# LN1's statistics at slot 4 of VectorE's program, and the clearing of the opening's buffers behind those of the second batch

## The chip, the cores and the metric

The kernel runs on one core of a Trainium2 chip. What counts is the device time of one execution in microseconds (us). Within a core TensorE (PE; PEld is its weight load), VectorE (DVE), ScalarE (ACT), GpSimd (POOL) and SyncE (SP, which here only issues DMAs) each run a program of their own, in its order, and wait for one another through semaphores.

## The reference

32 batches of 256 tokens, 128 features, float32. `ln` is a layer norm without weights:

```
n   = ln(x)
qkv = einsum('bsm,qhkm->qbhsk', n, w_qkv)          # 16 heads of 8
att = softmax(causal(q k^T / sqrt(8))) v           # [b, h, s, 8]
x1  = x + ln(concat_heads(att) @ w_o^T)
g   = sigmoid(ln(x1) @ Wq^T @ routers^T)           # 255 gates of a binary tree of depth 8
p   = products of g and 1-g along each path        # 256 leaves
out = x1 + ln((p @ leaf_values) @ Wout_w^T + Wout_b)
```

The first `ln` is LN1 below, the one on the attention's output LN2, that of x1 LN3, the last LN4.

## The kernel before

**Steps and slots.** All programs are written out by the same two loops (`for st in steps(): for slot in range(SLOTS)`): 41 steps of 12 slots. Each piece of work on a batch has a time T, and is done for batch b in step b + T // 12, slot T % 12. So in a settled step some nine batches are in flight, and the order within a slot is that of the `if`s in the code. Step s does LN1's statistics of batch s, which stand in slot 1 (`T_LN1_STATS` = 1).

**LN1.** VectorE takes `bn_stats` of both halves of xin (`stats_of`, L660) early in the slot and `bn_aggr` (`aggregate`, L666) late in it, behind the reduction that the slot holds. POOL's `rstd_of` follows with four operations one behind the other: vare (L399), rstd (L402), mr (L406), nmr (L409). ScalarE normalizes in slot 7 (xn, L500), TensorE transposes xn in slot 9 (L898) and multiplies by the weights of Q and K in slot 11. xin was loaded ten slots before its statistics.

**Q and K in three bf16 parts.** VectorE subtracts the first part in slot 0 of the next step (rest, L702), ScalarE makes the second, VectorE subtracts it in slot 2 (parts, L708; "LOW" below). SP spills the parts to DRAM in slot 4 (L340) and from slot 7 on stacks them into kd and qs with twelve DMAs (L360, L363).

**Scores.** Ten units n = 0..9 of a batch run through two passes. In the first TensorE makes masked scores in the smax banks and VectorE takes row maxima (L740 for n = 0, 1, 5, 6; L745 and L748 for 2, 3, 7, 8; L752 for 4, 9). n = 0, 1, 2, 3, 4 lie in slots 4 to 8, n = 5, 6 in slots 10, 11, n = 7, 8, 9 in slots 0, 1, 2 of the next step. A unit's scores wait until the unit two before it is reduced. Slot 2 ends with the split of the maxima (four small operations, L766 to L773; "the split"), whose parts TensorE transposes in slot 5 (L920; "M" below). ScalarE copies them (mrows) and SP puts them beside qs (L347) for the second pass, in which ScalarE takes the exponentials (L612). pvps (L795, slots 2, 5, 8, 11) multiplies them by the values.

**Behind the attention.** Slot 4: TensorE transposes the sums (L928), VectorE takes the reciprocals (L718) early in the slot and, behind n = 0's reduction, the product onorm (L780). TensorE transposes onorm in slot 6 (L936) and multiplies by w_o in slot 8; ScalarE squares the result (L483), POOL makes LN2's rstd, ScalarE yn (L489) in slot 10, POOL adds x1 (L428), and VectorE takes LN3's statistics of x1 in slot 11. The tree's levels (L676 to L688) lie in slots 8 to 11. LN4's sums come from ScalarE.

**POOL's order.** Slot 0 has the last addition (L442), slot 1 LN1's four operations, slot 8 LN2's, slot 9 x1, slot 10 LN4's, slot 11 LN3's.

**The opening.** In step 1, behind LOW, VectorE clears vaug and centres one weight (`set_buffers`). In step 2, behind LOW, it centres the others (`centre_weights`), for which it waits for TensorE's products of weights.

Of the kernel before, what the change touches and what calls it, by code (L numbers as in the profile page):

```python
# [57 lines left out]
SLOTS = 12  # L58
# [3 lines left out]


T_LOAD = -9
T_LN1_STATS, T_LN1_NORM = 1, 7
J_XT = 9
J_QK, T_QK_REST, T_QK_MID, T_QK_LOW, T_SPILL, T_STACK = 11, 12, 13, 14, 16, 19
J_V = 27
# [92 lines left out]
def sandwich_kernel(nc, x, w_qkv, w_o, Wq, routers, leaf_keys, leaf_values, Wout_w, Wout_b, out):  # L161
# [3 lines left out]
    with ExitStack() as ctx:  # L165
# [450 lines left out]
        def _(dve):  # L616
# [17 lines left out]
            def set_buffers():  # L634
                for i in range(2, 4):
                    nc.vector.memset(vaug[i][:, :, :, :], 0.0).then_inc(vset, 1)
                dve.wait_ge(vset, 5)
                for i in range(4):
                    for ab in range(2):
                        last = nc.vector.memset(vaug[i][64 - 64 * ab:128 - 64 * ab, :, :, 16 * ab + DK:16 * ab + DK + 1], 1.0)  # L640
                last.then_inc(buffers_set, 1)
                dve.wait_ge(w_loaded, 112)
                centre(wqc[:, :], wraw[:, W_FQ, :], 128)
# [46 lines left out]
            for st in steps():  # L690
                for slot in range(SLOTS):
# [14 lines left out]
                    if b:  # L706
                        dve.wait_ge(mid_ready, b.count(1, 1))
                        nc.vector.tensor_tensor(parts[b.two][:, 2::3, :], rest[b.two][:, :, :],  # L708
                                                parts[b.two][:, 1::3, :], ALU.subtract).then_inc(lo_ready, 1)
                    if st.number == 1 and slot == T_QK_LOW % SLOTS:  # L710
                        set_buffers()
                    if st.number == 2 and slot == T_QK_LOW % SLOTS:
                        centre_weights()
# [335 lines left out]
```

## Time and profile before

| | |
|---|---|
| median of 3 runs | 536.78 us (536.24 to 541.24) |
| profiled execution, time | 538.25 us |
| profiled execution, span (first to last instruction) | 536.4 us |
| mean granted TensorE clock | 0.97 |
| busy: PE, ACT, DVE, POOL | 87%, 82%, 76%, 36% |

A busy share is an average over stages with different limits. The chain of waits is followed back from the last instruction, at each step to what released it. Starts are microseconds from the span's start, and the instruction behind one on its engine can start before the first has ended, so the cost of an instruction in a row of them is the distance of two starts.

### The profile page before, as it was taken

The numbers are of one execution on the slowest core, as the hardware profiler recorded it, in microseconds if no ns is written. First come the engines' busy times: TensorE is split into PE (matmuls) and PEld (weight loads), VectorE is DVE, ScalarE is ACT, GpSimd is POOL, SyncE is SP. The second block draws the span as 40 slices with busy tenths as digits, with TensorE's granted clock in tenths as the row PEclk, the third lists the DMA queues.
The fourth block names the chain that finished last, engine by engine and source line by source line (L and its number), as shares of the span: only waits on it lengthen the run. The fifth ranks groups of instructions, "written<-read, shape, count | busy, mean of one in ns | idle before, by whom it ended". The sixth has DMA issues, their size and how long they took to land.

```text
span 536.4 us, 23649 instructions
## 1 busy us (share of the span) xinstructions
PE 468.5 (87%) x9075; PEld 320.4 (60%) x9075; DVE 405.7 (76%) x1468; ACT 440.9 (82%) x1226; POOL 195.5 (36%) x402
## 2 busy tenths in 40 slices
PE   2567789999999999999999999999999999999953
PEld 1344456666666666666666666666666666666633
DVE  1757778888888888888888888888888888886231
ACT  2414788899999999999999999999999999988863
POOL 7201232434333444434343334444343433233352
PEclk9967999999999999999999999999999999999995
DMA  2233333333333333333333333332333333320001
GB/s 78 87 111 99 116 97 98 94 110 102 101 100 99 104 111 91 107 98 105 111 99 106 101 99 103 111 111 83 101 106 109 103 99 93 90 65 13 12 11 29
DMA packets 59586, 49.11 MB, mean 92 GB/s; under 512 B 11090, under 2 KB 53330, under 8 KB 59474
## 3 DMA queue, kind: packets, MB, share of 16 engines
q1 hardware_dynamic: 58480, 47.14, 30.0%
q8 instruction: 72, 1.18, 0.9%
q10 hardware_dynamic: 994, 0.46, 0.3%
q14 instruction: 40, 0.33, 0.2%
HBM read 30.02 MB, written 16.78 MB: 87 GB/s over the span
## 4 chain that ended last, share of the span: by engine, by line
PE 49%; DVE 29%; issue 8%; SPq 6%; ACT 3%; DMA 3%; ACTq 1%; POOL 1%; DVEq 0%; POOLq 0%
PE misc L795 16%; PE smax L795 13%; PE pvps L795 8%; DVE mx L740 5%; DVE rest L702 3%; DVE mx L752 3%; PE sexp L795 3%; DVE parts L708 3%; SPq L360 3%; PE misc L965 2%; SPq L363 2%; DVE stats L660 2%; DMA qs<-spill 2%; PE misc L936 2%; DVE mv L666 2%
## 5 line engine op out<-in xcount | busy, mean ns | idle before, releaser
L612 ACT ACTIVATE probs<-sexp 128x512 f32<-128x512 f32 x320 | 192.7, 606 | 16.1 <-PE sexp L795 10.9
L795 PE MATMUL smax<-kd,qs 48*64 48x256 bf16 (+3 forms) x2048 | 125.0, 233 | 0.0
L795 PE MATMUL sexp<-qs,kd 51*64 51x256 bf16 (+3 forms) x2048 | 123.2, 231 | 0.0
L740 DVE TENSOR_REDUCE mx<-smax 128x2 f32<-128x512 f32 x128 | 86.1, 674 | 24.1 <-PE smax L795 23.8
L745 DVE TENSOR_REDUCE mx<-smax 128x2 f32<-128x384 f32 x128 | 70.3, 549 | 44.3 <-PE smax L795 44.3
L795 PE MATMUL smax<-mask,identb 64*64 64x256 bf16 (+1 forms) x640 | 88.5, 273 | 13.1 <-DMA qs<-spill 7.0
L795 PE MATMUL pvps<-probs,vaug 128*32 128x256 f32 (+3 forms) x2048 | 96.1, 305 | 0.0
L402 POOL TENSOR_TENSOR rstd<-vare,neghalf 128x2 f32<-128x2 f32 x128 | 89.8, 701 | 10.0
L795 PE MATMUL sexp<-identb,mask 64*64 64x256 bf16 (+1 forms) x640 | 87.6, 270 | 0.8 <-ACT probs L612 0.7
L795 PEld LDWEIGHTS smax<-kd,qs 48*64 48x64 bf16 x2048 | 87.2, 109 | 0.3
L795 PEld LDWEIGHTS sexp<-qs,kd 51*64 51x64 bf16 x2048 | 85.8, 107 | 0.0
L399 POOL TENSOR_TENSOR vare<-msq,eps 128x2 f32<-128x2 f32 x64 | 12.6, 197 | 193.5 <-ACT square L483 193.5
L795 PEld LDWEIGHTS smax<-mask,identb 64*64 64x64 bf16 x640 | 34.5, 104 | 67.6 <-DVE mx L740 21.5
L795 PEld LDWEIGHTS pvps<-probs,vaug 128*32 128x32 f32 x2048 | 50.8, 109 | 22.7 <-issue 7.0
L399 POOL TENSOR_TENSOR vare<-mv,eps 128x2 f32<-128x2 f32 x64 | 26.7, 417 | 100.6 <-DVE mv L666 100.5
L752 DVE TENSOR_REDUCE mx<-smax 128x4 f32<-128x512 f32 x64 | 43.9, 686 | 5.9 <-PE smax L795 5.8
L795 PE MATMUL misc<-xT,wqk 128*128 128x256 f32 x128 | 39.8, 437 | 2.5 <-ACT xT L448 2.5
L682 DVE SCALAR_TENSOR_TENSOR tree<-u,tree 128x4 f32<-128x4 f32 (+2 forms) x192 | 38.9, 203 | 3.6
L686 DVE SCALAR_TENSOR_TENSOR tree<-u,tree 128x4 f32<-128x4 f32 (+2 forms) x192 | 38.2, 199 | 0.0
L483 ACT ACTIVATE square<-misc 128x128 f32<-128x128 f32 x128 | 33.9, 275 | 4.4 <-PE misc L795 4.4
L795 PE MATMUL misc<-wg,x1T 128*128 128x256 f32 x128 | 36.5, 408 | 0.0
L795 PEld LDWEIGHTS sexp<-identb,mask 64*64 64x64 bf16 x640 | 34.3, 104 | 3.3 <-ACT probs L612 2.1
(110 smaller groups left out, 963.4 us busy)
## 6 DMA issues: line engine op xcount, KB each, us to landing
spill<-parts SPq DMA_DIRECT2D x32, 384.0 KB, 2.8
kd<-spill SPq DMA_DIRECT2D x64, 96.0 KB
qs<-spill SPq DMA_DIRECT2D x64, 96.0 KB
xin<-in_L_attn_x_dram SPq DMA_DIRECT2D x32, 128.0 KB, 2.5
kd<-spill SPq DMA_DIRECT2D x64, 64.0 KB
qs<-spill SPq DMA_DIRECT2D x64, 64.0 KB
out_dram<-outb SPq DMA_DIRECT2D x32, 128.0 KB, 1.9
kd<-spill SPq DMA_DIRECT2D x64, 32.0 KB
```

What stands on the lines that cost most here:

```text
L360: sp.dma_start(kd[b.four][rows, :, :].rearrange("p h t -> p (h t)"), rows_of[ab, :, 3 + part:4 + part, :].broadcast_to([DK, n, PAIRS * 256 ...
L399: nc.gpsimd.tensor_tensor(vare[k][two][:, :], variance, eps[:, :], ALU.add).then_inc(step, 1)
L402: nc.gpsimd.tensor_tensor(rstd[k][two][:, :], vare[k][two][:, :], neghalf[:, :], ALU.pow).then_inc(step, 1)
L483: nc.scalar.activation(square[:, k // 2, b.two, t, :], src[:, 128 * t:128 * t + 128], ACT.Square, scale=float(D) ** -0.5, accum_out=msq[k] ...
L612: nc.scalar.activation(probs[b.two][:, n, :], sexp[n % 2][:, :], ACT.Exp, scale=float(DK) ** -0.5).then_inc(exp_done, 1)
L682: nc.vector.scalar_tensor_tensor(out=L[:, :, 2 * n:4 * n:2], in0=U[:, :, n - 1:2 * n - 1], scalar=1.0, in1=L[:, :, n:2 * n], op0=ALU.subtr ...
L686: nc.vector.scalar_tensor_tensor(out=dst, in0=U[:, :, n - 1:2 * n - 1], scalar=1.0, in1=L[:, :, n:2 * n], op0=ALU.add, op1=ALU.mult).then_ ...
L702: nc.vector.tensor_tensor(rest[b.two][:, :, :], misc[J_QK % MISC_BANKS][:, :].rearrange("p (a n) -> p a n", a=2), parts[b.two][:, 0::3, :] ...
L740: nc.vector.tensor_reduce(mx[b.two][:, first:first + 2, 3], S.rearrange("p (h t) -> p h t", h=2), AX_X, ALU.max).then_inc(max_done, 1)
L745: nc.vector.tensor_reduce(mx[b.two][:, first:first + 2, 2], S.rearrange("p (h t) -> p h t", h=2)[:, :, 0:192], AX_X, ALU.max)
L752: nc.vector.tensor_reduce(mx[b.two][:, first:first + 4, 1], S.rearrange("p (h t) -> p h t", h=4), AX_X, ALU.max).then_inc(max_done, 1)
L795: return nc.tensor.matmul(dst, lhsT, rhs, start=start, stop=stop, skip_group_check=True)
```

## The change

`T_LN1_STATS` goes from 1 to 4. It sets three places: on VectorE both `stats_of(0)` and `aggregate(0)` leave slot 1 for slot 4 (the first now stands ahead of the reciprocals and n = 0's reduction, the second between that reduction and onorm); on POOL `rstd_of(0)` goes to slot 4, as do the three clearings of kd in step 0, and with no other work in slots 1 to 4 its order stays what it is. On VectorE `set_buffers` goes from behind LOW in slot 2 to slot 5 of step 1, which now is behind the second batch's statistics; LOW of the first batch comes ahead of these. No instruction and no DMA is added or taken away.

```diff
-T_LN1_STATS, T_LN1_NORM = 1, 7
+T_LN1_STATS, T_LN1_NORM = 4, 7
@@ VectorE's program
                         dve.wait_ge(mid_ready, b.count(1, 1))
                         nc.vector.tensor_tensor(parts[b.two][:, 2::3, :], rest[b.two][:, :, :],
                                                 parts[b.two][:, 1::3, :], ALU.subtract).then_inc(lo_ready, 1)
-                    if st.number == 1 and slot == T_QK_LOW % SLOTS:
+                    if st.number == 1 and slot == T_LN1_STATS + 1:
                         set_buffers()
                     if st.number == 2 and slot == T_QK_LOW % SLOTS:
                         centre_weights()
```

## Rows read from the trace of the kernel before

**Rows 1.** Busy time by stretch: us, then busy us (x instructions), granted clock, DMA.
```profile
81.56:450.38 368.82, 346.82 (x7071) 236.93 (x7075) 307.82 (x1127) 338.65 (x945) 144.57 (x297) 1.00 0.35 102
450.38:464.62 14.24, 13.90 (x287) 9.51 (x291) 11.76 (x43) 13.40 (x38) 4.17 (x8) 1.00 0.33 96
```

**Rows 2.** VectorE in order of time, slots 1 and 2: start, us, line, operation.
```profile
298.70 0.47 DVE L660 BATCH_NORM_STATS2 stats<-xin 128x6 f32<-128x128 f32 x2
299.10 0.54 DVE L745 TENSOR_REDUCE mx<-smax 128x2 f32<-128x384 f32 x1
...
299.75 0.23 DVE L666 BATCH_NORM_AGGREGATE mv<-stats 128x2 f32<-128x6 f32 x2
299.91 0.65 DVE L708 TENSOR_TENSOR parts<-rest,parts 128x512 bf16<-128x512 f32 x1
```

**Rows 3.** The chain of waits: M in a settled step, onorm's handoff in the drain.
```profile
302.19 0.23 PE misc L920
...
513.76 0.14 issue
```

**Rows 4.** VectorE in step 32, which has no batch for LN1 left.
```profile
463.77 0.35 DVE L718 RECIPROCAL rden<-misc 128x32 f32<-128x32 f32 x1
464.03 0.63 DVE L740 TENSOR_REDUCE mx<-smax 128x2 f32<-128x512 f32 x1
464.58 0.41 DVE L780 TENSOR_TENSOR onorm<-misc,rden 128x256 f32<-128x256 f32 x1
```

**Rows 5.** TensorE in order of time: step 32, then L936 behind a wait.
```profile
464.00 0.23 PE L920 MATMUL misc<-identb,mparts 128*96 128x128 bf16 x1
...
465.35 0.44 PE L936 MATMUL misc<-ident,onorm 128*128 128x128 f32 x2
465.72 0.30 PE L795 MATMUL smax<-mask,identb 64*64 64x256 bf16 x2
...
513.90 0.41 PE L936 MATMUL misc<-ident,onorm 128*128 128x128 f32 x2 [1.00 <-DVE onorm L780]
514.15 1.03 PE L795 MATMUL misc<-wg,x1T 128*128 128x256 f32 x4
```

**Rows 6.** ScalarE's normalization xn in a settled step.
```profile
290.26 0.87 ACT L500 ACTIVATE xn<-xin,nmr,rstd 128x128 f32<-128x128 f32 x2
```

**Rows 7.** POOL in order of time: LN1 of batch 0, LN3 of step 5, x1 and LN1 settled.
```profile
4.30 0.20 POOL L399 TENSOR_TENSOR vare<-mv,eps 128x2 f32<-128x2 f32 x1
...
5.64 0.20 POOL L409 TENSOR_TENSOR nmr<-zero,mr 128x2 f32<-128x2 f32 x1
...
76.17 0.20 POOL L399 TENSOR_TENSOR vare<-mv,eps 128x2 f32<-128x2 f32 x1 [1.35 <-DVE mv L666]
...
294.71 0.73 POOL L428 TENSOR_TENSOR x<-xin,yn 128x256 f32<-128x256 f32 x1 [0.80 <-ACT yn L489]
...
300.06 0.56 POOL L399 TENSOR_TENSOR vare<-mv,eps 128x2 f32<-128x2 f32 x1 [0.94 <-DVE mv L666]
...
301.77 0.20 POOL L409 TENSOR_TENSOR nmr<-zero,mr 128x2 f32<-128x2 f32 x1
```

**Rows 8.** VectorE beside POOL: rest at the start of step 6, LN3's statistics settled.
```profile
76.01 0.66 DVE L702 TENSOR_TENSOR rest<-misc,parts 128x512 f32<-128x512 f32 x1
...
295.59 0.47 DVE L660 BATCH_NORM_STATS2 stats<-x 128x6 f32<-128x128 f32 x2
```

**Rows 9.** VectorE in step 2: LOW of batch 1, the last weight, the first maxima.
```profile
23.71 0.69 DVE L708 TENSOR_TENSOR parts<-rest,parts 128x512 bf16<-128x512 f32 x1
...
27.44 0.29 DVE L655 SCALAR_TENSOR_TENSOR lvb<-lva,lvd 128x128 f32<-128x128 f32 x1
30.03 1.29 DVE L740 TENSOR_REDUCE mx<-smax 128x2 f32<-128x512 f32 x2 [2.30 <-PE smax L795]
```

**Rows 10.** SP's spill of batch 1.
```profile
26.51 0.46 SPq L340 DMA_DIRECT2D spill<-parts  x1
```

**Rows 11.** The chain of waits in the opening: TensorE transposes batch 2's xn.
```profile
33.33 0.62 PE misc L898 x2
```

## The prediction

> **What bounds the kernel now.** I read busy time by stretch first. From 81.56 to 450.38 the kernel is settled: 25 steps, from one pvps of slot 5 to the next, in 368.82 us, so 14.753 us each, at the full granted clock. TensorE is busy for 346.82 of that, ScalarE for 338.65, VectorE for 307.82; no engine fills the period, so it is a loop through several of them [rows 1].
>
> The chain of waits, read over one period, shows which. From M (the transposition of the split maxima, 302.19) it runs on TensorE without a break to the scores of n = 5 in slot 10. There VectorE takes over and, but for TensorE's slot 2, keeps the chain until its split releases the next M [rows 3]. VectorE in order of time has LN1's statistics inside that second half, between n = 7, n = 8 and LOW, with no gap around them [rows 2]. In TensorE's half the view of waits shows VectorE idle ahead of the reductions, for scores. So the statistics stand where VectorE sets the pace, and slot 4 lies at the border: M has just been released, but onorm is still to come.
>
> The trace also holds a step without LN1: step 32 has no batch left for it. From slot 5 of step 31 to slot 5 of step 32 everything else runs as before (TensorE 13.90 busy), and this period takes 14.24 us [rows 1]. That is the change's first half, measured.
>
> **What is removed.** In slot 1 the two bn_stats cost 299.10 - 298.70 = 0.40 and the two bn_aggr 299.91 - 299.75 = 0.16, together 0.56 [rows 2]. The period without them is 14.753 - 14.24 = 0.51 shorter [rows 1]. I take 0.51, since it includes whatever TensorE and ScalarE then allow; 0.56 is the bound above. Below, with M held by TensorE or ScalarE in a step that also has new batches, I let half survive, 0.25. It counts in slot 1 of steps 7 to 31, before which the opening's DMA chain sets the pace: 25 x 0.51 = 12.8 us.
>
> **What is added in slot 4.** Step 32 gives the undisturbed order around M (464.00): the reciprocals start at 463.77, n = 0's reduction at 464.03, onorm at 464.58 and ends at 464.99 [rows 4]; TensorE wants it for L936 at 465.35 and goes on to n = 2's scores at 465.72 [rows 5]. The statistics ahead of the reciprocals push all that by 0.40, the aggregates behind n = 0 add 0.15 to 0.16: onorm ends at 465.54. Where TensorE did wait for onorm, in the drain, it started 0.14 us after its end [rows 3]: 465.68 here. Behind a wait the next matmul followed L936 by 514.15 - 513.90 = 0.25, where without one it follows by 465.72 - 465.35 = 0.37 [rows 5]; the weights are in by then. So n = 2's scores come at 465.93 instead of 465.72: a new stall of 0.21, or 0.17 if the statistics cost here what their removal gave (0.51). I take 0.20; the bounds are 0.07 (no handoff: a start at 465.54) and 0.33 (no shortening behind the wait: 465.68 against 465.35). It falls in the half where TensorE sets the pace without a break, so it is paid in full, in steps 6 to 31: 26 x 0.20 = 5.2 us.
>
> Queued behind the moved statistics on VectorE are the reciprocals, n = 0, onorm and n = 1. n = 0 releases n = 2's scores and would be done at M + 1.06, against scores due at 465.93, M + 1.9; n = 1 ends near M + 2.1, and n = 3's scores come behind those of n = 2 and the product of the gates. Only onorm is late.
>
> **What depends on the statistics.** POOL's four operations and xn. POOL's order is unchanged, and no DMA is issued from there; SP's queue and ScalarE's are not passed. The aggregates now end at 465.21, M + 1.21, where they used to end 2.2 us before M. xn starts at 290.26 [rows 6], which is M + 2.82 (M one period before 302.19), and with the new stall ScalarE wants it at M + 3.02. POOL takes from vare's start to nmr's end 1.91 us in slot 1 (300.06 to 301.97), but 1.54 for batch 0 (4.30 to 5.84); the difference is vare, 0.56 against 0.20 [rows 7]. In slot 1 vare runs beside LOW, whose two inputs both lie in SBUF [rows 2]. In slot 4 its neighbour is onorm, which reads one input from PSUM, as rest does, and beside rest the vare of LN3 took 0.20 between steps 5 and 6 [rows 7, 8]. So I take 1.54: with 0.08 for the handoff nmr is there at M + 2.83, 0.19 before ScalarE wants it, and costs nothing. If that cover were gone, see the first rival.
>
> The Trainium skill (GPSIMD Engine Reference, Key points) says that GpSimd shares its SBUF interfaces with VectorE and contends with VectorE instructions that have two SBUF inputs. By that rule vare leaves its contention behind when it leaves LOW, which is 528.9 us as below; by the 0.56 of its present place alone it would be 531.9.
>
> **The opening.** In step 1 LOW of batch 0 keeps its time (it waits for ScalarE), and batch 1's statistics come behind it instead of in front; with LOW's 0.6 and the wait ahead of it I put xn 0.9 later. That lies under SP's issues: LOW of batch 1 moves from 23.71 to about 24.6 and its end from 24.40 to 25.3, while SP gets to its spill only at 26.51 [rows 9, 10]. In step 2 the statistics of batch 2 come behind the last weight (27.73) and their aggregates behind n = 0's reduction, which starts at 30.03 [rows 9]. Aggregates at 30.9, nmr at 32.5, xn at 33.4: TensorE gets to transpose it at about 33.55 instead of 33.33 [rows 11], 0.2 late on the path. In step 3 the 0.5 of slot 1 is gained ahead of the first split, which releases SP's chain of mrows and stacking. Net -0.25 us once; from +1.5 (a second such delay, or a later return of the clock) to -1.0. `set_buffers` starts some 0.6 later, the length of the statistics; vaug is first wanted for the values of batch 0 in slot 3 of step 2, and the whole of step 2's slots 0 to 2 lies between.
>
> **Sum.** -12.8 + 5.2 - 0.25 = -7.9 us. It is made on an execution with a span of 536.4 and a time of 538.25; the median, 536.78, lies 1.5 below that time, 0.4 above the span. Taken off the median: 528.9 us, a period of about 14.44.
>
> **Rivals.** *POOL as slow as before (chance 0.20).* vare is held in slot 4 too, nmr comes at M + 3.20, and xn 0.2 late. ScalarE runs without a gap from there to yn, so x1 comes late by as much, and LN3's statistics start only 0.15 after POOL's x1 ends (295.44 against 295.59) [rows 7, 8]. That costs 0.05 to 0.20 a period, 0.12 in the middle: 25 x 0.12 = 3.0 us, 531.9 us. For it speaks the 0.56 at the only settled place, against it the 0.20 beside rest.
>
> *M is held elsewhere (0.09).* In step 32 TensorE reached M at about the moment the split ended; with new batches ScalarE has 338.65 / 25 = 13.5 us of work in a period that would be 14.4 [rows 1]. If only 0.25 of the removal survives: -6.3 + 5.2 - 0.25, 535.4 us.
>
> *No stall at L936 (0.07).* Another wait of TensorE's absorbs the 0.20, and the move is all gain: 536.78 - 13.0 = 523.7 us. Against it: the chain shows no wait in TensorE's half.
>
> *Slower (0.06).* One mechanism: POOL's rstd, 0.7 of its chain, is held as well, and xn becomes the bound. From the point where nmr comes after about M + 3.65 (POOL's four operations taking 2.4 instead of 1.54) the whole gain of 0.3 is gone and 0.2 more, through xn, yn, x1 and LN3's statistics; with 2.5, LN3's statistics start 0.6 late, the period is 14.44 + 0.55, and the time 536.8 + 25 x 0.25 = 543 us. Against it: without vare the chain takes 1.91 - 0.56 = 1.35 in slot 1 and 1.54 - 0.20 = 1.34 for batch 0, so the rest of it was held in neither place [rows 7].
>
> **How the numbers follow.** The forecast has 0.58. About 1% (5.4 us) is what a measurement of this kernel can tell from no change; the line is at 531.4. Faster by more: nearly all of the forecast's cases (a stall of 0.33 in every step would be 532.3), all of the one without a stall, a fifth of the slow POOL: 0.66. Slower by more: 0.07. Same: 0.27. The range, 525.0 to 533.5, takes in the forecast with its bounds and the slow POOL, and leaves out the rest.
>
> **What the changed profile would show.** Right: periods near 14.44; L936 with an idle time of about 0.2 before it, put down to onorm; vare of LN1 at 0.20, beside onorm; nmr ending before ScalarE is free for xn; M as early behind rest as in step 32. Wrong: ScalarE idle before xn, put down to nmr; VectorE idle before LN3's statistics, put down to x1; TensorE's idle time before M as long as before (the first term then is empty); SP's mrows of step 3 later than before.

## The result and the profile after

The changed kernel takes 532.05 us (median of 4 runs, 531.62 to 532.26), the kernel before in the same series 537.81 (4 runs, 536.24 to 541.24): a ratio of 0.9881, 95% interval 0.9843 to 0.992. It is faster by 1.2% in this series; 528.9 us was forecast. The profiled execution took 531.94 us with a span of 530.1; before, the span was 536.4.

Busy time by stretch, after: us, then the busy us of PE, PEld, DVE, ACT and POOL (x instructions), granted clock, DMA share, GB/s. The row holds 25 steps.

```profile
79.22:442.13 362.91, 348.14 (x7076) 237.08 (x7079) 307.90 (x1126) 336.03 (x946) 135.16 (x297) 1.00 0.35 104
```

TensorE has the same work in 5.9 us less, 14.52 us a step instead of 14.75 [rows 1]. POOL lost 9.4 us of busy time; vare, 0.36 shorter in each of 25 steps (rows below), makes up 9.0 of it.

The cleanest measure of a step is the distance from one M to the next. Over the 24 steps from M of step 7 to M of step 31 it is (441.23 - 92.83) / 24 = 14.517; before it was (449.75 - 95.61) / 24 = 14.756. So 0.24 a step was gained. What lies behind it, first on VectorE in order of time, after: start, us, line, operation.

```profile
295.73 0.19 DVE L773 TENSOR_TENSOR mparts<-mrest,mparts 128x32 bf16<-128x32 f32 x1
295.83 0.48 DVE L660 BATCH_NORM_STATS2 stats<-xin 128x6 f32<-128x128 f32 x2
296.23 0.34 DVE L718 RECIPROCAL rden<-misc 128x32 f32<-128x32 f32 x1
296.49 0.63 DVE L740 TENSOR_REDUCE mx<-smax 128x2 f32<-128x512 f32 x1
297.03 0.23 DVE L666 BATCH_NORM_AGGREGATE mv<-stats 128x2 f32<-128x6 f32 x2
297.18 0.39 DVE L780 TENSOR_TENSOR onorm<-misc,rden 128x256 f32<-128x256 f32 x1
```

The statistics take 0.40 ahead of the reciprocals, the aggregates 0.15 ahead of onorm, as the sum had it. TensorE in order of time around M, after (at the end of a row: idle time before it, and its releaser):

```profile
295.66 0.27 PE L795 MATMUL sexp<-qs,kd 51*64 51x256 bf16 x2
296.06 0.23 PE L920 MATMUL misc<-identb,mparts 128*96 128x128 bf16 x1
...
297.72 0.41 PE L936 MATMUL misc<-ident,onorm 128*128 128x128 f32 x2 [0.23 <-DVE onorm L780]
298.06 0.30 PE L795 MATMUL smax<-mask,identb 64*64 64x256 bf16 x2
```

And M in the kernel before:

```profile
302.19 0.23 PE L920 MATMUL misc<-identb,mparts 128*96 128x128 bf16 x1 [0.64 <-DVE mparts L773]
```

Two things are to be seen. M still starts 0.14 behind the split's end (295.73 + 0.19 = 295.92, then 296.06), but TensorE, done with the row ahead of M at 295.93, is idle for only 0.13 there, where it was idle for 0.64. The difference is 0.51 us, the gain of the removal. And L936 has an idle time before it now, put down to onorm. From M to the matmul behind L936 it is 298.06 - 296.06 = 2.00; step 32 of before had 465.72 - 464.00 = 1.72 [rows 5]. The new stall is 0.28 long. The view of waits between 200 and 400 us says the same: waiting engine, line, releaser; total, times, longest. The row for M, which led this list before, is gone, as an idle time of 0.13 is too short for this view.

```profile
PE misc L936 <- DVE onorm L780: 3.3, 14, 0.2
```

And the chain of waits now runs over VectorE's aggregates and onorm:

```profile
297.03 0.23 DVE mv L666 x2
297.26 0.32 DVE onorm L780
297.58 0.14 issue
297.72 0.41 PE misc L936 x2
```

POOL and ScalarE in order of time, after:

```profile
297.34 0.20 POOL L399 TENSOR_TENSOR vare<-mv,eps 128x2 f32<-128x2 f32 x1 [3.84 <-DVE mv L666]
...
298.68 0.20 POOL L409 TENSOR_TENSOR nmr<-zero,mr 128x2 f32<-128x2 f32 x1
...
299.16 0.86 ACT L500 ACTIVATE xn<-xin,nmr,rstd 128x128 f32<-128x128 f32 x2
```

vare takes 0.20 beside onorm, where it took 0.56 beside LOW [rows 7]. nmr is ready at 298.88 = M + 2.82, xn starts at M + 3.10 without an idle time before it. POOL costs nothing here.

### The profile page after: what moved, and what is told of

It is laid out like the page before. It is cut to its first block, busy times and chain, and to the rows that moved or that the text cites. A ratio compares the mean times of both kernels' runs of the same rounds, so it can differ in the third digit from the quotient of the medians.

```text
span 530.1 us, 23649 instructions
## 1 busy us (share of the span) xinstructions
PE 475.3 (90%) x9075; PEld 324.1 (61%) x9075; DVE 405.9 (77%) x1468; ACT 437.9 (83%) x1226; POOL 183.6 (35%) x402
## 4 chain that ended last, share of the span: by engine, by line
PE 53%; DVE 23%; issue 9%; SPq 6%; ACT 3%; DMA 2%; POOL 1%; ACTq 1%; DVEq 0%; POOLq 0%
PE misc L795 21%; PE smax L795 13%; PE pvps L795 8%; DVE mx L745 5%; PE sexp L795 4%; DVE mx L752 4%; SPq L360 3%; PE misc L936 2%; SPq L363 2%; PE misc L898 2%; DMA qs<-spill 2%; DVE mx L740 2%; DVE mx L748 2%; PE misc L952 2%; DVE onorm L780 2%
## 5 line engine op out<-in xcount | busy, mean ns | idle before, releaser
L399 POOL TENSOR_TENSOR vare<-mv,eps 128x2 f32<-128x2 f32 x64 | 15.3, 240 | 179.3 <-DVE mv L666 179.2
L795 PE MATMUL misc<-wg,x1T 128*128 128x256 f32 x128 | 37.7, 419 | 0.0
```

The source lines that it names most:

```text
L399: nc.gpsimd.tensor_tensor(vare[k][two][:, :], variance, eps[:, :], ALU.add).then_inc(step, 1)
L795: return nc.tensor.matmul(dst, lhsT, rhs, start=start, stop=stop, skip_group_check=True)
```

## The experiments

One table holds what all of them have in common. "xn" is the start of xn behind M, taken at one settled step; the period is the mean over the 24 steps from M of step 7 to M of step 31; the column before the last is the period less xn, and the last compares each kernel with the kernel before in its own series of runs.

| kernel | xn, us behind M | period | period - xn | ratio to before (95%) |
|---|---|---|---|---|
| before | 2.82 | 14.756 | 11.94 | 1 |
| changed kernel | 3.10 | 14.517 | 11.42 | 0.9881 (0.9843 to 0.992) |
| changed kernel, run again | | 14.515 | | 0.9871 (0.9847 to 0.9896) |
| buffers cleared ahead | 3.10 | 14.518 | 11.42 | 0.994 (0.992 to 0.9961) |
| aggregates behind onorm | 3.17 | 14.590 | 11.42 | 0.9902 (0.9877 to 0.9927) |
| onorm ahead of n = 0 | 2.83 | 14.245 | 11.42 | 0.9739 (0.9715 to 0.9764) |
| statistics twice | 3.49 | 14.908 | 11.42 | 1.0082 (1.0054 to 1.011) |
| one more POOL operation | 3.49 | 14.914 | 11.42 | 1.0097 (1.0072 to 1.0122) |
| statistics in slot 6 | 2.82 | 14.242 | 11.42 | 0.9742 (0.9706 to 0.9779) |

The last column but one splits the period at xn: the removal is the step from 11.94 to 11.42, once and for all; all that the variants do to one another lies between M and xn, and shows in the period to within 0.01.

**Statistics twice: does onorm's lateness pass on in full?** The two `bn_stats` stand twice ahead of the reciprocals; the second pair goes to a buffer of its own that nobody reads.

```diff
+                        for t in range(2):
+                            nc.vector.bn_stats(stats_twice[b.two][:, t, :], xin[b.eight][:, t, :])
```

> The two bn_stats of LN1 are done twice in slot 4 (the first pair into a tile that nothing reads), 0.40 us more on VectorE ahead of the reciprocals. If slot 4 pays through onorm, in full: period 14.52 + 0.40 = 14.92, about 10 us slower than the changed kernel, 542 us, slower than the kernel before. If VectorE has room there beyond the wait seen: less than 0.2 a period.

543.09 us, ratio 1.0082, near the 542 expected for a price paid in full. The period rises by 14.908 - 14.517 = 0.39 for 0.40 of work, and the whole of it shows as idle time before the same matmul (L939 in this kernel is L936 of the changed kernel). TensorE in order of time:

```profile
302.86 0.23 PE L923 MATMUL misc<-identb,mparts 128*96 128x128 bf16 x1
...
304.90 0.41 PE L939 MATMUL misc<-ident,onorm 128*128 128x128 f32 x2 [0.62 <-DVE onorm L783]
```

So time on VectorE ahead of onorm is on the path from the point where the stall begins, one for one.

**onorm ahead of n = 0: is the stall the whole price?** The order of slot 4 becomes statistics, reciprocals, aggregates, onorm, n = 0; no work is added or removed.

```diff
+                    [aggregate(0) and onorm, moved up behind the reciprocals]
                     ...
                     [n = 0's reduction]
-                    [aggregate(0) and onorm]
```

> In slot 4 the order statistics, reciprocals, aggregates, onorm, n = 0 (instead of statistics, reciprocals, n = 0, aggregates, onorm). If the price of slot 4 is TensorE's wait for onorm: onorm ends near M + 1.0, no wait before L936, period 14.24 to 14.30, 5 to 7 us faster than the changed kernel (525 to 527 us). n = 0 then ends near M + 1.55, just ahead of n = 2's scores. If the loop is held at M by TensorE or ScalarE in steps that have new batches: not below 14.4.

524.38 us, ratio 0.9739: 14 us less than the kernel before in the same series, 7 to 8 less than the changed kernel in its two series, and a little more than the 5 to 7 expected. VectorE and TensorE in order of time:

```profile
307.13 0.48 DVE L660 BATCH_NORM_STATS2 stats<-xin 128x6 f32<-128x128 f32 x2
307.53 0.34 DVE L718 RECIPROCAL rden<-misc 128x32 f32<-128x32 f32 x1
307.79 0.19 DVE L666 BATCH_NORM_AGGREGATE mv<-stats 128x2 f32<-128x6 f32 x2
307.91 0.42 DVE L729 TENSOR_TENSOR onorm<-misc,rden 128x256 f32<-128x256 f32 x1
308.25 1.28 DVE L752 TENSOR_REDUCE mx<-smax 128x2 f32<-128x512 f32 x2
...
307.36 0.23 PE L920 MATMUL misc<-identb,mparts 128*96 128x128 bf16 x1
...
308.71 0.44 PE L936 MATMUL misc<-ident,onorm 128*128 128x128 f32 x2
309.08 0.30 PE L795 MATMUL smax<-mask,identb 64*64 64x256 bf16 x2
```

onorm ends at 308.33, L936 comes at M + 1.35 with no idle time, and the matmul behind it at M + 1.72, both as in step 32 of before [rows 5]. The period is 14.245. That measures both terms of the sum: the removal is worth 14.756 - 14.245 = 0.51 a step, the stall 14.517 - 14.245 = 0.27.

**Statistics in slot 6: is anything left to gain?** They stand a step earlier, in slot 6, behind onorm; batch 0's go ahead of the loops, `set_buffers` behind LOW.

```diff
-T_LN1_STATS, T_LN1_NORM = 4, 7
+T_LN1_STATS, T_LN1_NORM = -6, 7
```

> LN1's statistics of batch s + 1 in slot 6 of step s, where VectorE waits 0.5 to 0.8 us for the scores of n = 2 and of n = 3 (batch 0's ahead of the loops; the buffers cleared in slot 2 of step 1 as in the kernel before). If the price in slot 4 was onorm's lateness alone: no wait before L936, period 14.24 to 14.26 as with onorm ahead, 523 to 527 us. If LN1's 0.56 of VectorE costs something wherever it stands: 14.4 or more.

524.74 us, ratio 0.9742, a period of 14.242: the same as with onorm ahead of n = 0, within both intervals. Two places that keep the statistics out of onorm's way give the same period, which is that of a step without LN1 (14.24 in [rows 1]); the place itself has no price beyond the wait that it causes.

**Aggregates behind onorm: POOL's cover.** Only `aggregate(0)` moves, from ahead of onorm to behind it.

```diff
-                    [aggregate(0)]
                     [onorm]
+                    [aggregate(0)]
```

> The aggregates go behind onorm in slot 4. If the price of slot 4 is TensorE's wait for onorm: onorm 0.15 earlier, the wait before L936 falls from 0.23 to about 0.1, the period from 14.52 to 14.37 to 14.45, 2 to 4 us faster than the changed kernel; nmr then ends near M + 3.1 and xn is up to 0.2 late, which may take a part back. If xn sets the price: the period rises above 14.52 by 0.1 to 0.3.

533.53 us, ratio 0.9902. L936 comes at M + 1.52 instead of 1.66, so the stall is 0.14 shorter; yet the period is 0.07 longer. The 2 to 4 us less that the first theory expected did not come; the second, that xn sets the price, had the direction and expected 0.1 to 0.3. POOL, ScalarE and VectorE in order of time:

```profile
300.44 0.20 POOL L409 TENSOR_TENSOR nmr<-zero,mr 128x2 f32<-128x2 f32 x1
...
305.12 0.73 POOL L428 TENSOR_TENSOR x<-xin,yn 128x256 f32<-128x256 f32 x1 [0.80 <-ACT yn L489]
...
300.67 0.88 ACT L500 ACTIVATE xn<-xin,nmr,rstd 128x128 f32<-128x128 f32 x2
...
305.46 0.48 DVE L682 SCALAR_TENSOR_TENSOR tree<-u,tree 128x64 f32<-128x64 f32 x1
305.85 0.23 DVE L686 SCALAR_TENSOR_TENSOR tree<-u,tree 128x64 f32<-128x64 f32 x1
306.00 0.47 DVE L660 BATCH_NORM_STATS2 stats<-x 128x6 f32<-128x128 f32 x2
```

nmr ends at 300.64, M + 3.14, and xn starts 0.03 behind it: xn is now held by POOL. It is 0.07 later behind M than in the changed kernel, and the period is 0.07 longer. The second half of the rows shows how that reaches VectorE: yn is late, so x1 is, and the tree's level beside x1 took 0.48 instead of 0.26 as in the changed kernel (rows below), ahead of LN3's statistics. The level behind it starts at 305.85, the moment x1 ends (305.12 + 0.73). The changed kernel's rows, and last one from its drain, where no x1 runs beside the level:

```profile
303.61 0.72 POOL L428 TENSOR_TENSOR x<-xin,yn 128x256 f32<-128x256 f32 x1 [0.80 <-ACT yn L489]
304.16 0.26 DVE L682 SCALAR_TENSOR_TENSOR tree<-u,tree 128x64 f32<-128x64 f32 x1
...
476.66 0.23 DVE L682 SCALAR_TENSOR_TENSOR tree<-u,tree 128x64 f32<-128x64 f32 x1
```

In the changed kernel, too, the level ends 0.09 behind x1 (304.42 against 304.33), and takes 0.03 longer than in the drain. So x1 is on the path there already, if only just.

**One more POOL operation: the price of a late xn.** An operation of POOL that nobody reads, of the form of rstd, goes ahead of LN1's four.

```diff
+                if k == 0:
+                    nc.gpsimd.tensor_tensor(late[:, :], eps[:, :], neghalf[:, :], ALU.pow)
```

> POOL does one power more (0.70, into a tile that nothing reads) ahead of LN1's four operations in slot 4, so nmr ends 0.78 later, near M + 3.6, where ScalarE wants it for xn at M + 3.1. If xn late is paid in full, as 0.2 late cost 0.21 a period with the aggregates behind onorm: 0.5 late, period 14.52 + 0.5 = 15.0, 12 us slower than the changed kernel, about 544 us. If only TensorE's transposition in slot 9 sets xn's due time: less than 0.1 a period, 532 to 535 us.

543.72 us, ratio 1.0097, a period 0.40 longer, where 0.5 was expected of an xn 0.5 late. POOL, ScalarE and VectorE in order of time (line numbers are 3 higher):

```profile
306.15 0.70 POOL L400 TENSOR_TENSOR late<-eps,neghalf 128x2 f32<-128x2 f32 x1 [3.93 <-DVE mv L669]
306.82 0.20 POOL L402 TENSOR_TENSOR vare<-mv,eps 128x2 f32<-128x2 f32 x1
...
308.13 0.20 POOL L412 TENSOR_TENSOR nmr<-zero,mr 128x2 f32<-128x2 f32 x1
...
308.36 0.88 ACT L503 ACTIVATE xn<-xin,nmr,rstd 128x128 f32<-128x128 f32 x2 [0.29 <-POOL nmr L412]
...
312.82 0.73 POOL L431 TENSOR_TENSOR x<-xin,yn 128x256 f32<-128x256 f32 x1 [0.81 <-ACT yn L492]
312.96 0.67 DVE L685 SCALAR_TENSOR_TENSOR tree<-u,tree 128x64 f32<-128x64 f32 x1
313.55 0.22 DVE L689 SCALAR_TENSOR_TENSOR tree<-u,tree 128x64 f32<-128x64 f32 x1
```

vare is 306.82 - 306.15 = 0.67 later; xn is only 3.49 - 3.10 = 0.39 later, so 0.28 was cover. Those 0.39 come back as 0.40 in the period, with L936 at M + 1.65 as in the changed kernel. A late xn is therefore paid in full by itself, with TensorE's stall as it was. The rows show why there is no room: x1 ends at 313.55, the tree's next level starts at 313.55, and LN3's statistics, which need x1, come behind it at 313.70. Whether the held level or the wait for x1 alone would cost as much was not separated. Behind LN3's statistics on VectorE come rest and the reductions up to the split, which releases M. This way from xn to the next M takes the 11.42 of the table in every kernel without the statistics in slot 1.

**Buffers cleared ahead: the second edit.** LN1 stays in slot 4; `set_buffers` goes back behind LOW of step 1, which now is ahead of the second batch's statistics.

```diff
-                    if st.number == 1 and slot == T_LN1_STATS + 1:
+                    if st.number == 1 and slot == T_QK_LOW % SLOTS:
                         set_buffers()
```

> LN1's statistics in slot 4 as in the changed kernel, but the buffers cleared in slot 2 of step 1 again, ahead of the second batch's statistics. The settled periods stay at 14.52 us for every theory. If the second edit matters: the clearing and centring (3.9 us before) stand ahead of batch 1's statistics, its xn comes 3 to 4 us later, and since TensorE transposes and multiplies it ahead of the first scores, the opening ends 1.5 to 3 us later. If the opening hides it under SP's issues and their DMAs: within 0.5 us of the changed kernel.

535.75 us, ratio 0.994, with the changed kernel's period. The second edit matters, by more than the 1.5 to 3 us expected. The difference lies in the opening. VectorE in order of time in this kernel, from clearing to LOW of the second batch:

```profile
15.63 0.91 DVE L636 MEMSET vaug<- 128x1024 f32 x1 [0.16 <-issue]
...
19.58 0.49 DVE L660 BATCH_NORM_STATS2 stats<-xin 128x6 f32<-128x128 f32 x2
...
28.34 0.69 DVE L708 TENSOR_TENSOR parts<-rest,parts 128x512 bf16<-128x512 f32 x1 [0.69 <-ACT parts L448]
```

And in the changed kernel:

```profile
14.73 0.48 DVE L660 BATCH_NORM_STATS2 stats<-xin 128x6 f32<-128x128 f32 x2
15.66 0.91 DVE L636 MEMSET vaug<- 128x1024 f32 x1 [0.16 <-issue]
...
23.55 0.69 DVE L708 TENSOR_TENSOR parts<-rest,parts 128x512 bf16<-128x512 f32 x1 [0.70 <-ACT parts L448]
```

Behind the clearing the second batch's statistics start 4.85 later, LOW 4.79, and M of step 3 comes at 45.08 instead of 40.74. This execution began 0.66 later as a whole (ScalarE's table load, 6.71 against 6.05 us), so some 3.7 us belong to the order, and 535.75 - 532.05 = 3.7 in the medians, taken from two series, agrees. The first edit alone would have been worth about half of what both are.

**The changed kernel, run again.**

> The changed kernel once more, on the same chip as the two others: period 14.52, and within 0.5% of 532 us; the time from step 32's M to the end shows whether its 74.4 us in the profile of the changed kernel (72.4 before) comes again.

531.21 us, ratio 0.9871, the same period. It was there for the opening and the drain, which differ between executions: M of step 6 at 80.04 here against 78.56; from M of step 32 to the end 72.4 us here against 74.4. Busy time by stretch shows where the drain's difference lies: the fourth to the sixth 12 us behind M of step 32, first in the changed kernel,

```profile
491.74:503.74 12.00, 9.75 (x144) 6.68 (x143) 3.77 (x21) 9.94 (x29) 3.86 (x9) 1.00 0.04 13
503.74:515.74 12.00, 8.01 (x35) 6.45 (x35) 3.77 (x21) 5.73 (x20) 5.37 (x10) 0.71 0.04 12
515.74:527.74 12.00, 5.90 (x22) 4.28 (x20) 2.56 (x15) 4.51 (x17) 3.19 (x6) 0.50 0.08 22
```

then in the kernel before:

```profile
500.00:512.00 12.00, 9.75 (x144) 6.69 (x143) 3.76 (x21) 9.93 (x29) 3.86 (x9) 1.00 0.05 13
512.00:524.00 12.00, 6.55 (x37) 4.83 (x37) 4.09 (x25) 6.59 (x22) 5.36 (x10) 0.90 0.08 23
524.00:536.00 12.00, 4.88 (x20) 3.94 (x19) 2.24 (x13) 3.67 (x15) 3.25 (x6) 0.50 0.08 22
```

Up to 48 us behind M of step 32 the two are the same. Then the granted clock falls from 2.4 to 1.2 GHz (0.50 in the last stretch), earlier in the one (a mean of 0.71 over the stretch before) than in the other (0.90), and TensorE is busy for longer (8.01 against 6.55 us, then 5.90 against 4.88). The changed kernel shows both lengths in its two profiles, so this is not the change.

## Why the prediction was right, and where it missed

The direction, the two terms of the loop and the size of the first were right. The second term was too small, and a late xn was priced too low as its path was taken to have room. The two ends of the program moved by -2.3 and +2.0 us, which the sum did not have; that these nearly cancel is luck, not foresight.

| term, us in all | predicted | measured (spans) | from |
|---|---|---|---|
| removal in slot 1 | -12.8 | -12.8 | 25 x (14.756 - 14.245) |
| stall at L936 | +5.2 | +6.8 | 25 x (14.517 - 14.245) |
| opening | -0.25 | -2.3 | M of step 6: 80.90, then 78.56 |
| drain | 0 | +2.0 | from M of step 32 to the end: 72.4, then 74.4 |
| sum | -7.9 | -6.3 | 536.4, then 530.1 |

**Removal: right.** 0.51 from the step without LN1 [rows 1] is what the kernel without a stall shows. The reason given for 0.51 instead of 0.56, what TensorE and ScalarE then allow, is not borne out: M still starts 0.14 behind the split. "M is held elsewhere" falls, as 0.51 survived and not 0.25. It was near, though: TensorE reaches M 0.01 behind the split's end (295.93 against 295.92).

**Stall: the term that was mis-sized.** Predicted were 0.20 from a start at M + 1.68 and a next matmul 0.25 behind L936; the start came at M + 1.66, the next matmul 0.34 behind it. The 0.25 was read in the drain, where another matmul follows [rows 5]; that the weights are in by then is not what the rows show, as the load of the next weights starts 0.14 behind L936 (513.90). In the loop it starts 0.34 behind L936 (297.72), after an idle time. PEld first in the drain of the kernel before, then in a settled step after:

```profile
514.04 0.73 PEld L795 LDWEIGHTS misc<-wg,x1T 128*128 128x128 f32 x4
...
298.06 0.11 PEld L795 LDWEIGHTS smax<-mask,identb 64*64 64x64 bf16 x2 [0.17 <-issue]
```

Ahead of n = 2's scores the distance from L936 to the next matmul is 0.34 behind a wait (the changed kernel, aggregates behind onorm, one more POOL operation) and 0.37 without one, so the wait gives back 0.03, not 0.12. The 0.27 measured lies midway between the 0.20 taken and the upper bound of 0.33; with it the period is 14.52 instead of 14.44. What holds the load in the loop was not tried. "No stall at L936" falls, and the onorm-first kernel shows what it would have been worth: 14.4 us less than the kernel before in its series, against the 13.0 worked out for it.

**POOL and xn: right in place, too low in price.** vare at 0.20 and nmr at M + 2.82 (2.83 predicted) are as the sum had them, so "POOL as slow as before" and the slower case did not come. The Trainium skill (GPSIMD Engine Reference, Key points) has GpSimd contend for shared SBUF interfaces with VectorE instructions of two SBUF inputs. The trace agrees: 0.56 beside LOW, 0.20 beside onorm. But the rival priced an xn 0.20 late at 0.05 to 0.20 a step. The extra operation shows that it is paid in full, 0.40 for 0.39, and the cover is 0.28. Had vare kept its extra 0.36, the period would have lost an estimated 0.08 (0.36 less the cover). The step that failed here is the path: the prediction followed TensorE from L936 to the scores of n = 5, and gave xn, yn and x1 some of the 0.15 between x1's end and LN3's statistics as room. There is none: those 0.15 are a tree level that starts only as x1 ends (313.55 to 313.70 with one more POOL operation), and VectorE, coming from the scores of n = 5, is held 0.03 by x1 in the changed kernel as it is.

**Opening: not settled in size.** The predicted late xn of batch 2 is there in the changed kernel (TensorE's transposition of it at 31.84, 0.20 behind xn). But M of step 6 came 2.3 earlier, outside the range given; 1.07 of that lie ahead of any changed instruction (ScalarE's table load 7.12, then 6.05), which leaves 1.3. The second profile of the same kernel has only 0.9 in all, and 0.4 when its table load (6.65) is set off in the same way. One profile of the kernel before doesn't tell what of the rest is its own.

**Drain: no part of the change.** The +2.0 is in one of the two profiles of the changed kernel and not in the other.

**The base.** The span forecast was 536.4 - 7.9 = 528.5 and came out at 530.1, a miss of 1.6. The forecast in time missed by 532.05 - 528.9 = 3.2, since it was taken off a median only 0.4 above the profiled span; the later median of the kernel before is 537.81, 1.4 above that span.

## What to carry to other kernels

Work moved out of one engine's half of a loop lands in front of something in the other half: look up the first consumer behind the new place with the least slack, price the lateness one for one, and see whether that consumer's producer can be put ahead of it (here onorm ahead of n = 0, worth another 7 us at no cost). A distance between two instructions that is read at another neighbour (0.25 in the drain, 0.34 in the loop) is an estimate that needs bounds. Where a wait is shortened, the next one in line, here POOL's chain with 0.28 of cover, needs its price before the move.

## What the runs showed of the hardware beyond that

POOL and VectorE hold each other in both directions. vare on POOL took 0.56 beside LOW, 0.20 beside onorm. A tree level on VectorE with both inputs in SBUF took 0.23 with no x1 beside it, 0.26 in the changed kernel, 0.48 and 0.67 where POOL's addition x1 (two inputs in SBUF, 128x256) started 0.34 and 0.14 us ahead of it; in the last three it ended 0.08 to 0.09 behind x1, whenever it had started, and the addition itself stayed at 0.72 to 0.73. The end of a run took from 72.3 to 74.4 us behind M of step 32 in the nine profiles, more where the granted clock fell earlier: its mean from 48 to 60 us behind that M was 0.90 in the kernel before (72.4), 0.80 with one more POOL operation (73.1) and 0.71 in the first profile of the changed kernel (74.4).
